# A last stage rebuilt on TensorE products, two orders changed in the stage ahead of the main loop, and one wait moved inside the loop

## The chip, the cores and the metric
The kernel runs on one core of a Trainium2 chip. The core has TensorE (PE, matrix products into PSUM), VectorE (DVE), ScalarE (ACT), GpSimd (POOL) and SyncE (SP, which issues the DMA transfers); each has its own instruction stream and they meet only at semaphores. The metric is the device time of one execution in microseconds.

## The reference: what is computed
Two blocks in a row on four sequences of 1024 tokens with 128 features. First a chunked memory layer, of which only the end matters here:

```python
out = retrieved @ Wo.T
out = out * jax.lax.rsqrt(jnp.mean(out * out, -1, keepdims=True) + EPS) * norm_g
gate = hidden @ gW.T + gb
return out * gate
```

Then, between layer norms with residual additions, six layers of windowed attention and a gated feed-forward network (16 heads of 64, window 32). At the very end each token's 128 features are centred by their mean and divided by the square root of their variance plus 1e-5, and the residual that was kept before the six layers is added.

## The kernel before
Tokens are worked on in 32 "windows"; a window is 128 tokens, 32 from each of the four sequences, with 128 features. Four windows make a group of 128x512 numbers, so the stages outside the main loop run over 8 groups.

**The output stage** (`output`, L1474 to L1711) runs ahead of the main loop. For each group i, PE makes the gate and the output products, ACT copies the gate and squares the output (`begin(i)`, L1585 to L1593), DVE multiplies them (L1668), sums (L1670), centres (L1672) and sums the squares (L1674); ACT squares the centred numbers with running sums (`squared`, L1576) and makes the reciprocal root by Ln and Exp (`rstd`, L1581, L1583). POOL scales (L1621), subtracts from the residual (L1625, giving `x_made`) and, for i of 2 and more, scales one layer's feed-forward weights (L1634). The group before, i-1, then goes through a second norm ("mid"): DVE sums and centres it (L1680, L1684), ACT squares it and makes its root, DVE scales it (L1699), PE turns it (L1564) in iteration i+1 for the group i-2 of that iteration, and DVE (L1705) and ACT (L1614) place the halves in `XS`. Every engine's order is written out by hand and is followed strictly. In ACT's order one iteration is: squares of gated i, squares and root of mid i-1, root of gated i, `begin(i+1)`, placing of i-3. In DVE's it is: the four gated operations of i, the two mid operations of i-1, `gated_v` of i (L1692, which waits for the squares of gated i), scaling of mid i-1 (which waits for its root), placing of i-3. In iteration 1, PE makes 72 small bias products (L1554) ahead of the products of group 2.

**The main loop** (`stream`, L290 to L794) is a software pipeline over 192 tiles (6 layers of 32 windows), 186 of them in a hardware loop. On PE, iteration n waits for Wo and makes the output projection of tile n-4 (L431), waits for values, and turns the probabilities of n-3 (L414). Much later comes the centring product (L516) and then

```python
                if here(n, l):
                    pe.wait_ge(wqkv_in, loaded(n))
                    wait(pe, "x_copied", n, l)
```

(L519, L520) ahead of the projections (L402). `loaded(n)` is worked out in registers. The weights it waits for are loaded about a layer ahead.

**The last stage** (`finish`, L249 to L287, and `layer_norm`, L134 to L246) follows the loop. `XS` holds features 0 to 63 of a token in one column and features 64 to 127 one column further on. DVE gathers each window by two copies (L270, L271), PE turns it (L280), ACT copies four turned windows to SBUF (L286). After a block boundary `layer_norm` sums, scales the sum, centres (L207 to L209), ACT squares (L190), DVE sums (L214), ACT makes the root (L178, L180), DVE scales (L219), POOL adds the residual (L239), SP loads the residual two groups ahead (L168) and stores each group (L171, L173).

Of the kernel before, what the change touches and what calls it, by code (L numbers as in the profile page):

```python
# [15 lines left out]
ALU = mybir.AluOpType  # L16
# [232 lines left out]
def finish(nc, e):  # L249


    XS, ident, R0, R2 = (e[k] for k in ("XS", "ident", "R0", "R2"))
    DIM, NW, WIN = (e[k] for k in ("DIM", "NW", "WIN"))
    G = 4
    GROUPS = NW // G
    with ExitStack() as ctx:
        X = ctx.enter_context(nc.sbuf_tensor("X", [P, NW * DIM], F32))
        x_tile = ctx.enter_context(nc.sbuf_tensor("x_tile", [P, 2, P], F32))
        gathered = nc.alloc_semaphore("f_gathered")
        t_mm = nc.alloc_semaphore("f_mm")  # L260
        t_ev = nc.alloc_semaphore("f_ev")
        banks = [R0[:, 0:512], R0[:, 512:1024], R2[:, 0:512], R2[:, 512:1024]]
        with nc.Block() as block:
            @block.vector
            def _(dve):
                for w in range(NW):
                    if w >= 2:
                        dve.wait_ge(t_mm, w - 1)
                    xv = x_tile[:, w % 2, :].rearrange("p (b i) -> p b i", i=WIN)
                    dve.tensor_copy(xv[0:64], lower(XS, w)).then_inc(gathered, 1)  # L270
                    dve.tensor_copy(xv[64:128], upper(XS, w)).then_inc(gathered, 1)  # L271

            @block.tensor
            def _(pe):
                for w in range(NW):
                    g, j = w // G, w % G
                    if j == 0 and g >= 4:
                        pe.wait_ge(t_ev, g - 3)
                    pe.wait_ge(gathered, 2 * w + 2)
                    pe.transpose(banks[g % 4][:, j * P:(j + 1) * P], x_tile[:, w % 2, :], ident[:, :]).then_inc(t_mm, 1)  # L280

            @block.scalar
            def _(act):
                for g in range(GROUPS):
                    act.wait_ge(t_mm, G * (g + 1))
                    act.activation(X[:, g * G * DIM:(g + 1) * G * DIM], banks[g % 4][:, :], ACT.Copy).then_inc(t_ev, 1)  # L286
        layer_norm(nc, dict(DIM=DIM, NW=NW, out=e["out"], x_ready=None), X, e["x_mid"], "last")  # L287


def stream(nc, e):  # L290
# [12 lines left out]
    with ExitStack() as ctx:  # L303
# [78 lines left out]
        def here(t, loop):  # L382

            return loop or 0 <= t < TILES
# [6 lines left out]
        def loaded(t):  # L391

            return layer(t) * 16 + 16

        @block.tensor
        def _(pe):
# [28 lines left out]
            def body(n, par, l=None):  # L425
                if here(n - 4, l):
                    pe.wait_ge(wo_in, loaded(n - 4))
                    free(l, ("activations_made", n - 6))
                    wait(pe, "attn_in_sbuf", n - 4, l)
                    for p in range(PAIRS):  # L430
                        mm = pe.matmul(b6[:, 384:512], wo[:, p * DIM:(p + 1) * DIM], attn_out_t[:, p, :],  # L431
                                       start=(p == 0), stop=(p == PAIRS - 1))
                    mm.then_inc(s["attn_projected"], 1)
                if here(n - 3, l):
                    pe.wait_ge(s["values_by_key"], (n - 2) * (16 * 2 * B))
                if here(n - 2, l) and par == 0:
# [79 lines left out]
                    pe.matmul(b7[:, 0:P], center[:, :], MS[:, :, bass.ds(window(n - 4) * WIN, WIN)],  # L516
                              start=True, stop=True).then_inc(s["mid_centred"], 1)
                if here(n, l):
                    pe.wait_ge(wqkv_in, loaded(n))  # L519
                    wait(pe, "x_copied", n, l)  # L520
                    if not here(n - 3, l):
                        free(l, ("q_in_sbuf", n - 2), ("q_normed", n - 1))
                    project(n, par, 0, R0, "queries_made")
# [950 lines left out]
def output(nc, e):  # L1474
# [14 lines left out]
    with ExitStack() as ctx:  # L1489
# [78 lines left out]
        def _(act):  # L1568
# [29 lines left out]
            for i in range(GROUPS + 3):  # L1598
                if i < GROUPS:
                    act.wait_ge(s["gated_centred"], i + 1)  # L1600
                    squared(gated[i % 2], gated_unused, gated_var, i, "gated_squared")
                if 0 <= i - 1 < GROUPS:
                    act.wait_ge(s["mid_centred"], i)
                    squared(mid[(i - 1) % 2], mid_unused, mid_var, i - 1, "mid_squared")
                    rstd(mid_var, mid_log, mid_scale, i - 1, "mid_squared", "mid_logged", "mid_rstd", mid_eps)
                if i < GROUPS:
                    rstd(gated_v, gated_log, gated_scale, i, "gated_v_made", "gated_logged", "gated_rstd", out_eps)
                if i + 1 < GROUPS:
                    begin(i + 1)
                g = i - 3  # L1610
                if 0 <= g < GROUPS:
                    act.wait_ge(s["transposed"], g + 1)
                    dst = XS[64:128, :, g * G * WIN + 1:(g + 1) * G * WIN + 1].rearrange("p b (w i) -> p w b i", w=G)
                    act.activation(dst, spread(TURNED[g % 2], slice(64, 128)), ACT.Copy).then_inc(s["upper_placed"], 1)  # L1614
# [24 lines left out]
        def _(dve):  # L1639
# [20 lines left out]
            for i in range(GROUPS + 3):  # L1660
# [13 lines left out]
                    dve.tensor_reduce(out_squares[:, g, :], w3(squares[r]), AX.X, ALU.add).then_inc(s["out_summed"], 1)  # L1674
                if g == 0:
                    masks()
                g = i - 1
                if 0 <= g < GROUPS:
                    dve.wait_ge(s["x_made"], g + 1)
                    dve.tensor_reduce(mid_sum[:, g, :], w3(xg(g)), AX.X, ALU.add).then_inc(s["x_summed"], 1)  # L1680
                    if g >= 2:
                        dve.wait_ge(s["mid_squared"], g - 1)
                    dve.wait_ge(s["x_summed"], g + 1)
                    dve.scalar_tensor_tensor(out=w3(mid[g % 2]), in0=bc(mid_sum, g), scalar=1.0 / DIM, in1=w3(xg(g)),  # L1684
                                             op0=ALU.mult, op1=ALU.subtract).then_inc(s["mid_centred"], 1)
                g = i
                if g < GROUPS:

# [4 lines left out]
                                             op0=ALU.mult, op1=ALU.add).then_inc(s["gated_v_made"], 1)  # L1693
                g = i - 1
                if 0 <= g < GROUPS:
                    if g >= 2:
                        dve.wait_ge(s["transposed"], g - 1)
                    dve.wait_ge(s["mid_rstd"], g + 1)
                    dve.scalar_tensor_tensor(out=w3(mid_normed[g % 2]), in0=w3(mid[g % 2]), scalar=-1.0, in1=bc(mid_scale, g),  # L1699
                                             op0=ALU.mult, op1=ALU.mult).then_inc(s["mid_made"], 1)  # L1700
                g = i - 3
                if 0 <= g < GROUPS:
                    dve.wait_ge(s["transposed"], g + 1)
                    dst = XS[0:64, :, g * G * WIN:(g + 1) * G * WIN].rearrange("p b (w i) -> p w b i", w=G)
                    dve.tensor_copy(dst, spread(TURNED[g % 2], slice(0, 64))).then_inc(s["lower_placed"], 1)  # L1705
# [98 lines left out]
```

## Time and profile before
| | |
|---|---|
| time before, median of 3 | 3442.37 us (3438.62 to 3443.03) |
| the profiled execution's own time | 3446.39 us |
| its span | 3444.6 us |
| PE, DVE, ACT, POOL busy, share of the span | 94%, 74%, 77%, 86% |
| main loop, from about 316 to about 3394 us of the span | |
| last stage, from 3394.8 us to the end | 49.8 us |

The span runs from the first to the last recorded instruction; some 2 us of the execution's time lie around it. Busy shares say little about a stage by themselves: an engine that is busy may be waiting in a chain, and an idle one may cost nothing.

### The profile page before, as it was taken

What the parts mean: (1) busy time and instruction counts of PE and PEld (TensorE: products, weight loads), DVE (VectorE), ACT (ScalarE), POOL (GpSimd) and SP (SyncE); (2) the same over time, 40 slices, a digit from 0 to 9 for tenths busy, and PEclk for the clock granted to TensorE, in tenths of its full rate; (3) what the DMA queues carried; (4) which work ended last, traced back from release to release, by engine and by line L of the source; (5) the groups of instructions that cost most, each with busy time, mean ns of one, the idle gap of its engine ahead of it and who ended that gap; (6) DMA issues with size and microseconds to landing.
All of it is one profiled execution on the core that took longest, in us unless ns stands there. A gap on an engine that the chain in (4) does not pass through costs nothing. (4 is left out here: it accounts for less than half of the span.)

```text
span 3444.6 us, 176715 instructions
## 1 busy us (share of the span) xinstructions
PE 3236.4 (94%) x74436; PEld 2429.2 (71%) x74436; DVE 2553.1 (74%) x4323; ACT 2661.5 (77%) x4315; POOL 2975.1 (86%) x1748
## 2 busy tenths in 40 slices
PE   4684899999999999999999999999999999999994
PEld 2463577777777777777777777777777777777773
DVE  6555577777777777777777777777777777777766
ACT  4444578888888888888888888888888888888873
POOL 1335789999999999999999999999999999999981
PEclk9556899999999999999999999999999999999996
DMA  0300111111211111211112111112111112111111
GB/s 28 119 7 25 46 30 32 36 31 37 71 37 30 37 30 46 62 37 30 37 30 62 46 36 31 36 32 73 35 34 33 34 34 55 34 33 35 32 32 55
DMA packets 96151, 137.78 MB, mean 40 GB/s; under 512 B 31840, under 2 KB 41312, under 8 KB 94816
## 3 DMA queue, kind: packets, MB, share of 16 engines
q1 hardware_dynamic: 95520, 136.98, 15.5%
q8 instruction: 37, 0.61, 0.1%
q14 instruction: 18, 0.15, 0.0%
q10 hardware_dynamic: 576, 0.05, 0.0%
HBM read 28.66 MB, written 4.19 MB: 10 GB/s over the span
## 5 line engine op out<-in xcount | busy, mean ns | idle before, releaser
L402 PE MATMUL R<-wqkv,xt 128*128 (+1 forms) x2304 | 1064.8, 599 | 13.2 <-POOL xt L720 13.2
L402 PEld LDWEIGHTS R<-wqkv,xt 128*128 128x128 f32 x2304 | 412.7, 192 | 391.3 <-issue 383.2
L742 POOL TENSOR_TENSOR rotated_q<-normed_q,scaled_tables 128x1024 f32<-128x1024 f32 x192 | 453.8, 2363 | 150.1 <-PE R L414 141.3
L744 POOL TENSOR_TENSOR normed_q<-normed_q,scaled_tables 128x1024 f32<-128x1024 f32 x192 | 455.0, 2370 | 15.1
L728 POOL TENSOR_TENSOR normed_k<-normed_k,scaled_tables 128x1024 f32<-128x1024 f32 x192 | 455.4, 2372 | 0.0
L737 POOL TENSOR_TENSOR rotated_k<-rotated_k,normed_k 128x1024 f32<-128x1024 f32 x192 | 454.2, 2366 | 0.1
L726 POOL TENSOR_TENSOR rotated_q<-rotated_q,normed_q 128x1024 f32<-128x1024 f32 x192 | 452.8, 2358 | 0.0
L724 POOL TENSOR_TENSOR rotated_k<-normed_k,scaled_tables 128x1024 f32<-128x1024 f32 x192 | 452.8, 2358 | 0.0
L431 PEld LDWEIGHTS b<-attn_out_t,wo 128*128 128x128 f32 x3072 | 376.2, 193 | 93.2 <-issue 93.2
L584 ACT ACTIVATE probs_t<-R 128x1024 f32<-128x1024 f32 x192 | 196.5, 1024 | 264.7 <-PE R L414 264.7
L431 PE MATMUL b<-attn_out_t,wo 128*128 128x128 f32 x3072 | 377.6, 277 | 2.1 <-issue 2.1
L694 DVE TENSOR_REDUCE row_max<-R 128x16 f32<-128x1024 f32 x192 | 235.1, 1224 | 160.9 <-PE R L502 154.3
L502 PE MATMUL R<-keys_t,queries_t 64*32 64x64 f32 x24576 | 335.6, 227 | 10.0 <-issue 10.0
L704 DVE SCALAR_TENSOR_TENSOR activated<-b,b1c,gate_gelu 128x128 f32<-128x128 f32 x576 | 166.6, 345 | 237.4 <-PE b L527 237.4
L502 PEld LDWEIGHTS R<-keys_t,queries_t 64*32 64x32 f32 x24576 | 292.4, 105 | 65.6 <-issue 54.9
L482 PE MATMUL R<-values_ring,probs_t 64*32 64x64 f32 x24576 | 286.6, 226 | 5.7 <-issue 5.4
L558 ACT ACTIVATE q_squares<-R 128x1024 f32<-128x1024 f32 x192 | 196.5, 1023 | 117.6 <-PE R L402 117.6
L687 DVE TENSOR_TENSOR attn_out<-R,inv_prob_sum 128x1024 f32<-128x1024 f32 x192 | 235.0, 1224 | 53.1 <-PE R L482 53.0
L482 PEld LDWEIGHTS R<-values_ring,probs_t 64*32 64x32 f32 x24576 | 254.9, 105 | 19.4 <-issue 6.3
L603 ACT ACT_TABLE_LOAD x192 | 246.3, 1283 | 3.4
L596 ACT ACT_TABLE_LOAD x192 | 246.3, 1283 | 3.4
L633 DVE TENSOR_REDUCE q_sums<-q_squares 128x16 f32<-128x1024 f32 x192 | 232.0, 1208 | 20.5 <-ACT q_squares L558 20.5
(272 smaller groups left out, 6773.6 us busy)
## 6 DMA issues: line engine op xcount, KB each, us to landing
values_ring<-values_raw SPq DMA_DIRECT2D x1536, 64.0 KB
wqkv<-in_Wqkv SPq DMA_DIRECT2D x6, 1536.0 KB, 6.8
MS<-in_hidden SPq DMA_DIRECT2D x2, 2048.0 KB, 8.5
wo<-in_Wo SPq DMA_DIRECT2D x6, 512.0 KB, 4.0
keys_t<-in_zeros SPq DMA_DIRECT2D x5, 512.0 KB, 4.2
w<-in_W SPq DMA_DIRECT2D x1, 2304.0 KB, 14.0
tab<-in_rotary SPq DMA_DIRECT2D x1, 2048.0 KB, 16.6
x_mid<-MS SPq DMA_DIRECT2D x8, 256.0 KB, 2.0
```

The lines of the kernel that those rows point to most:

```text
L402: mm = pe.matmul(region[:, 512 * h:512 * h + 512], x_tile[:, par, :], wf[:, bass.ds(o, 512)], start=True, stop=True)
L431: mm = pe.matmul(b6[:, 384:512], wo[:, p * DIM:(p + 1) * DIM], attn_out_t[:, p, :], start=(p == 0), stop=(p == PAIRS - 1))
L482: mm = pe.matmul(R0[t, o:o + DH], probs_t[q, p, t], values_ring[q, b, p * DH:(p + 1) * DH], start=True, stop=True)
L502: mm = pe.matmul(R4[t, a * HS + p * K2:a * HS + (p + 1) * K2], queries_t[q, p, t], keys_t[q, :, p, t], start=False, stop=True, skip_group_ ...
L596: act.preload_act_table_set(GELU)
L603: act.preload_act_table_set(LN_EXP)
L724: pool.tensor_tensor(Q4(rotated_k[:, :]), swapped(normed_k[:, :]), table(tp, 3), ALU.mult).then_inc(s["k_sin"], 1)
L726: pool.tensor_tensor(rotated_q[:, :], rotated_q[:, :], normed_q[:, :], ALU.add).then_inc(s["q_rotated"], 1)
L728: pool.tensor_tensor(Q4(normed_k[:, :]), Q4(normed_k[:, :]), table(tp, 2), ALU.mult).then_inc(s["k_cos"], 1)
L737: pool.tensor_tensor(rotated_k[:, :], rotated_k[:, :], normed_k[:, :], ALU.add).then_inc(s["k_rotated"], 1)
L742: pool.tensor_tensor(Q4(rotated_q[:, :]), swapped(normed_q[:, :]), table(par, 1), ALU.mult).then_inc(s["q_sin"], 1)
L744: pool.tensor_tensor(Q4(normed_q[:, :]), Q4(normed_q[:, :]), table(par, 0), ALU.mult).then_inc(s["q_cos"], 1)
```

## The change
There are three parts. (1) `finish` no longer gathers, turns and calls `layer_norm`. PE multiplies `XS` slices, as stationary operands of 64 rows and 32 columns, by the halves of the centring matrix (`center`, identity minus 1/128), so that turning and centring are one product that lands in PSUM; ACT squares it there, DVE sums and then scales it out of PSUM, POOL adds the residual, all in one block. All residual loads are issued at the start. `release` clears the semaphores and has a barrier. (2) In `output` ACT makes the root of gated i and `begin(i+1)` ahead of the squares and root of mid i-1; DVE places i-3 and makes `gated_v` of i ahead of the mid operations of i-1. (3) In the loop the wait for `wqkv_in` moves from ahead of the projections to behind the Wo products.

```diff
 def finish(nc, e):
+        X = sb("last_x", [P, GROUPS, N])
+        residual = sb("last_residual", [P, GROUPS, N])
+        squares = sb("last_squares", [P, 2, N])
...
+        @block.sync
+        def _(sp):
+            for g in range(GROUPS):
+                sp.dma_start(residual[:, g, :], x_mid[:, g * N:(g + 1) * N]).then_inc(s["residual_in"], 16)
+            for g in range(GROUPS):
+                sp.wait_ge(s["done"], g + 1)
+                sp.dma_start(out[:, g * N:(g + 1) * N], X[:, g, :]).then_inc(s["stored"], 16)
+            sp.wait_ge(s["stored"], 16 * GROUPS)
+        @block.tensor
+        def _(pe):
+            def add(g, half, shift, sig):
+                for j in range(G):
+                    o = (G * g + j) * WIN + shift
+                    for b in range(P // WIN):
+                        mm = pe.matmul(banks[g % 4][b * WIN:(b + 1) * WIN, j * DIM:(j + 1) * DIM], XS[half, b, o:o + WIN], center[half, :],
+                                       start=shift == 0 and j == 0, stop=shift == 1, skip_group_check=True)
+                mm.then_inc(s[sig], 1)
+            for g in range(GROUPS + 1):
+                if g < GROUPS:
+                    if g >= 4:
+                        pe.wait_ge(s["scaled"], g - 3)
+                    add(g, slice(0, 64), 0, "lower_made")
+                if g >= 1:
+                    pe.wait_ge(s["lower_made"], g)
+                    add(g - 1, slice(64, 128), 1, "centred")
+        @block.scalar
+        def _(act):
+            def rstd(g):
+                act.wait_ge(s["summed"], g + 1)
+                act.activation(last_log[:, g, :], last_var[:, g, :], ACT.Ln, bias=last_eps[:, 0:1], scale=1.0 / DIM).then_inc(s["logged"], 1)
+                act.wait_ge(s["logged"], g + 1)
+                act.activation(last_scale[:, g, :], last_log[:, g, :], ACT.Exp, scale=-0.5).then_inc(s["rstd"], 1)
...
+            for g in range(GROUPS):
+                if g >= 2:
+                    act.wait_ge(s["summed"], g - 1)
+                act.wait_ge(s["centred"], g + 1)
+                act.activation(squares[:, g % 2, :], banks[g % 4], ACT.Square).then_inc(s["squared"], 1)
+                if g >= 1:
+                    rstd(g - 1)
+            rstd(GROUPS - 1)
+        @block.vector
+        def _(dve):
+            dve.memset(last_eps[:, :], 1e-5).then_inc(s["eps_ready"], 1)
+            for g in range(GROUPS + 1):
+                if g < GROUPS:
+                    dve.wait_ge(s["squared"], g + 1)
+                    dve.tensor_reduce(last_var[:, g, :], w3(squares[:, g % 2, :]), AX.X, ALU.add).then_inc(s["summed"], 1)
+                if g >= 1:
+                    dve.wait_ge(s["rstd"], g)
+                    dve.tensor_tensor(w3(X[:, g - 1, :]), w3(banks[(g - 1) % 4]), last_scale[:, g - 1, :].unsqueeze(2).to_broadcast([P, G, DIM]),
+                                      ALU.mult).then_inc(s["scaled"], 1)
+        @block.gpsimd
+        def _(pool):
+            for g in range(GROUPS):
+                if g == 0:
+                    pool.wait_ge(s["residual_in"], 16 * GROUPS)
+                pool.wait_ge(s["scaled"], g + 1)
+                pool.tensor_tensor(X[:, g, :], X[:, g, :], residual[:, g, :], ALU.add).then_inc(s["done"], 1)
+    release(nc, s)
...
@@ stream, PE
                     mm.then_inc(s["attn_projected"], 1)
+                if here(n, l):
+                    pe.wait_ge(wqkv_in, loaded(n))
                 if here(n - 3, l):
                     pe.wait_ge(s["values_by_key"], (n - 2) * (16 * 2 * B))
...
                 if here(n, l):
-                    pe.wait_ge(wqkv_in, loaded(n))
                     wait(pe, "x_copied", n, l)
@@ output, ACT
                     squared(gated[i % 2], gated_unused, gated_var, i, "gated_squared")
+                    rstd(gated_v, gated_log, gated_scale, i, "gated_v_made", "gated_logged", "gated_rstd", out_eps)
+                if i + 1 < GROUPS:
+                    begin(i + 1)
                 if 0 <= i - 1 < GROUPS:
                     act.wait_ge(s["mid_centred"], i)
                     squared(mid[(i - 1) % 2], mid_unused, mid_var, i - 1, "mid_squared")
                     rstd(mid_var, mid_log, mid_scale, i - 1, "mid_squared", "mid_logged", "mid_rstd", mid_eps)
-                if i < GROUPS:
-                    rstd(gated_v, gated_log, gated_scale, i, "gated_v_made", "gated_logged", "gated_rstd", out_eps)
-                if i + 1 < GROUPS:
-                    begin(i + 1)
@@ output, DVE: the placing of i-3 and gated_v of i now stand here, ahead of the two mid operations of i-1
+                g = i - 3
+                if 0 <= g < GROUPS:
+                    dve.wait_ge(s["transposed"], g + 1)
+                    dst = XS[0:64, :, g * G * WIN:(g + 1) * G * WIN].rearrange("p b (w i) -> p w b i", w=G)
+                    dve.tensor_copy(dst, spread(TURNED[g % 2], slice(0, 64))).then_inc(s["lower_placed"], 1)
+                g = i
+                if g < GROUPS:
+                    dve.wait_ge(s["out_summed"], g + 1)
+                    dve.wait_ge(s["gated_squared"], g + 1)
+                    dve.scalar_tensor_tensor(out=gated_v[:, g, :], in0=out_squares[:, g, :], scalar=1e-5, in1=gated_var[:, g, :],
+                                             op0=ALU.mult, op1=ALU.add).then_inc(s["gated_v_made"], 1)
```

## Rows read from the trace of the kernel before

**Rows 1.** Stretch, length; busy us of PE, PEld, DVE, ACT, POOL; clock; DMA; GB/s.
```profile
330.00:3330.00 3000.00, 2975.60 (x70430) 2245.26 (x70431) 2291.05 (x3587) 2455.97 (x3779) 2844.16 (x1525) 0.99 0.16 39
3394.80:3413.20 18.40, 14.96 (x32) 5.83 (x32) 14.20 (x64) 4.81 (x9) 0.00 (x0) 0.50 0.00 0
```

**Rows 2.** Timeline of the end: start us, us, engine, line.
```profile
3440.91 1.26 POOL L239 TENSOR_TENSOR X<-X,last_res 128x512 f32<-128x512 f32 x1 [1.08 <-DMA last_res<-x_mid]
```

**Rows 3.** Groups of instructions by line, last stage: busy us, mean ns | idle before.
```profile
L214 DVE TENSOR_REDUCE last_va<-last_sq 128x4 f32<-128x512 f32 x8 | 5.4, 679 | 0.0
```

**Rows 4.** Timeline, PE, output stage: its first product and two runs of small products.
```profile
227.72 2.05 PE L1533 MATMUL pair<-gate_bias,ones 128*128 128x512 f32 x2 [2.06 <-DVE gate_bias L1646]
...
231.40 1.62 PE L1546 MATMUL bank<-woT,RT 32*32 32x128 f32 x32
...
234.89 1.07 PE L1546 MATMUL pair<-woT,RT 32*32 32x128 f32 x32
```

**Rows 5.** The product line alone, shortest, median and longest ns of one.
```profile
L1546 PE MATMUL pair<-woT,RT x128: 267/268/418, 234.9 to 290.5; 32*32 32x128 f32 x128
```

**Rows 6.** The page's DMA issues: the load of all hidden states.
```profile
MS<-in_hidden SPq DMA_DIRECT2D x2, 2048.0 KB, 8.5
```

**Rows 7.** Timeline of one iteration (i of 6) of the output stage.
```profile
285.24 0.69 DVE L1668 TENSOR_TENSOR big<-bank,big 128x512 f32<-128x512 f32 x1 [0.28 <-ACT big L1593]
...
285.79 0.66 PE L1564 MATMUL pair<-ident,big 128*128 128x128 f32 x4 [3.51 <-ACT XS L1614]
...
286.60 2.21 POOL L1634 TENSOR_SCALAR w<-w,lng 128x768 f32<-128x768 f32 x1
286.69 1.35 DVE L1672 SCALAR_TENSOR_TENSOR big<-o_gated_sum,big 128x512 f32<-128x512 f32 x1
...
288.95 1.85 PE L1546 MATMUL pair<-woT,RT 32*32 32x128 f32 x32
...
289.94 0.15 DVE L1692 SCALAR_TENSOR_TENSOR o_gated_v<-o_out_squares,o_gated_var 128x4 f32<-128x4 f32 x1
290.06 0.31 ACT L1576 ACTIVATE big<-big 128x128 f32<-128x128 f32 x1 [0.70 <-DVE big L1684]
...
291.37 0.30 ACT L1581 ACTIVATE o_mid_log<-o_mid_var,mid_eps 128x4 f32<-128x4 f32 x1
...
292.00 0.69 DVE L1699 SCALAR_TENSOR_TENSOR big<-big,o_mid_scale 128x512 f32<-128x512 f32 x1 [1.91 <-ACT o_mid_scale L1583]
...
292.35 0.60 ACT L1589 ACTIVATE big<-pair 128x512 f32<-128x512 f32 x1
292.41 1.19 POOL L1621 TENSOR_TENSOR big<-big,o_gated_scale 128x512 f32<-128x512 f32 x1 [3.61 <-ACT o_gated_scale L1583]
...
293.57 0.69 DVE L1668 TENSOR_TENSOR big<-pair,big 128x512 f32<-128x512 f32 x1 [0.28 <-ACT big L1593]
```

**Rows 8.** Timeline, ends of the output stage's second iteration and of the stage.
```profile
254.27 0.69 DVE L1668 TENSOR_TENSOR big<-bank,big 128x512 f32<-128x512 f32 x1 [6.37 <-ACT big L1593]
...
309.26 0.68 DVE L1705 COPY XS<-pair 64x512 f32<-64x512 f32 x1 [0.63 <-PE pair L1564]
```

**Rows 9.** PE's sequencer: register work of the moved wait; L409 from 2090 to 2126 us.
```profile
L519 PEldq FUSED_REGOPS  x186: 75/77/77, 427.4 to 3324.4; - x186
...
L409 PEldq EVENT_SEMAPHORE  x9: 51/51/1978, 2090.2 to 2121.4; - x9
```

**Rows 10.** Timeline, PE, around the wait's old place.
```profile
2100.48 0.94 PE L455 MATMUL b<-activated,w 128*128 128x128 f32 x6
2101.25 0.83 PE L464 MATMUL b<-normed_mid,w_now 128*128 128x128 f32 x6
...
2104.39 1.73 PE L502 MATMUL R<-keys_t,queries_t 64*32 64x64 f32 x128
...
2106.70 0.49 PE L516 MATMUL b<-MS,center 128*128 x2
2107.03 1.45 PE L402 MATMUL R<-wqkv,xt 128*128 x3
```

More of the change, by code:

```diff
@@ L249, in finish @@
 def finish(nc, e):
-    XS, ident, R0, R2 = (e[k] for k in ("XS", "ident", "R0", "R2"))
+    XS, center, R0, R2, x_mid, out = (e[k] for k in ("XS", "center", "R0", "R2", "x_mid", "out"))
     DIM, NW, WIN = (e[k] for k in ("DIM", "NW", "WIN"))
@@ L255, in finish @@
     GROUPS = NW // G
+    N = G * DIM
     with ExitStack() as ctx:
[L257 to L261, printed above, removed]
-        banks = [R0[:, 0:512], R0[:, 512:1024], R2[:, 0:512], R2[:, 512:1024]]
[L263 to L286, printed above, removed]
@@ L287, in finish, with sb @@
-        layer_norm(nc, dict(DIM=DIM, NW=NW, out=e["out"], x_ready=None), X, e["x_mid"], "last")
+        def sb(name, shape, dt=F32):
+            return ctx.enter_context(nc.sbuf_tensor(name, shape, dt))
+        X = sb("last_x", [P, GROUPS, N])
+        residual = sb("last_residual", [P, GROUPS, N])
+        squares = sb("last_squares", [P, 2, N])
+        last_var, last_log, last_scale = (sb("last_" + n, [P, GROUPS, G]) for n in ("var", "log", "scale"))
+        last_eps = sb("last_eps", [P, 1])
@@ new lines, in finish @@
+        names = "eps_ready residual_in lower_made centred squared summed logged rstd scaled done stored".split()
+        s = {n: nc.alloc_semaphore("f_" + n) for n in names}
+        banks = [R0[:, 0:512], R0[:, 512:1024], R2[:, 0:512], R2[:, 512:1024]]
+        block = ctx.enter_context(nc.Block())
+        w3 = lambda t: t.rearrange("p (w n) -> p w n", n=DIM)
+        @block.sync
[6 more added lines that the diff above has]
+            sp.wait_ge(s["stored"], 16 * GROUPS)
@@ new lines, in _ @@
+        @block.scalar
[5 more added lines that the diff above has]
+                act.activation(last_scale[:, g, :], last_log[:, g, :], ACT.Exp, scale=-0.5).then_inc(s["rstd"], 1)
+            act.preload_act_table_set(LN_EXP)
+            act.wait_ge(s["eps_ready"], 1)
+            for g in range(GROUPS):
[6 more added lines that the diff above has]
+            rstd(GROUPS - 1)
@@ L1685, in _ @@
                                              op0=ALU.mult, op1=ALU.subtract).then_inc(s["mid_centred"], 1)
-                g = i
-                if g < GROUPS:
-                    dve.wait_ge(s["out_summed"], g + 1)
-                    dve.wait_ge(s["gated_squared"], g + 1)
-                    dve.scalar_tensor_tensor(out=gated_v[:, g, :], in0=out_squares[:, g, :], scalar=1e-5, in1=gated_var[:, g, :],
-                                             op0=ALU.mult, op1=ALU.add).then_inc(s["gated_v_made"], 1)
                 g = i - 1
@@ L1700, in _ @@
                                              op0=ALU.mult, op1=ALU.mult).then_inc(s["mid_made"], 1)
[L1701 to L1705, printed above, removed]
             dve.wait_ge(s["biases_made"], 1)
```

## The prediction, made before the result was known
> **What bounds the kernel now.** I read the page first, then the stretches by windows, the chain of waits that ended last, and the timelines of the three places that the change touches. The main loop is 3000 of the 3444.6 us in its undisturbed part, and there PE is busy for 2975.6 of them at a granted clock of 0.99, the 2.4 GHz level [rows 1]. PE's own pace sets the loop; POOL comes next with 2844 us. The output stage ahead of the loop is bound by no engine but by a chain of small steps between ACT and DVE [rows 7]. The last stage has two halves one after the other: the gather, where DVE's 64 copies take 14.2 of 18.4 us and the clock has fallen to 0.50, 1.2 GHz [rows 1], and the norm, which ends with POOL's add at 3442.17 [rows 2]. From there to the span's end at 3444.6 are 2.4 us of storing. So the stage takes 49.8 us from 3394.8, and either half can be won where the engines that carry it are relieved.
>
> **The last stage.** All 64 copies, 32 transposes, 8 copies by ACT, one block boundary and DVE's sum, scale and centring per group go. What is added is PE work: per group 16 products for each half, and the compiler issues each 32-bit product as two instructions, so 32 per half and 16 halves. The trace of before has no product of 64x32 by 128 columns. The nearest row is L1546 (32x32 by 128 columns, the same 32 instructions for 16 products): 1.07 us when fast, 1.62 when partly slow [rows 4]. One instruction lasts 0.27 us [rows 5], so 31 steps take 0.80: 26 ns each, against about 110 ns for a product of 128 columns that has the whole array (0.77 minus 0.33 for the four instructions by which L455's run is longer than L516's, [rows 10]). Four column tiles thus run side by side. The loop's L502 has 64x32 tiles like the new ones: 128 instructions in 1.73 us, 13 ns for 64 columns [rows 10], so 26 ns for 128. I take 0.84 us for a half at 2.4 GHz and twice that, 1.68, at 1.2. If tiles that share the same 64 rows did not overlap it would be up to 3.4 us a half (a rival).
>
> The clock starts low: 0.50 through the gather [rows 1]. In the output stage it rose between the slow run at 231.4 and the fast one at 234.9 [rows 4], some 5 us after PE had begun at 227.7. With 5 us at the low level: three halves (lower 0, lower 1, upper 0) by 3399.95, 0.25 of latency, group 0 centred at 3400.2, and two halves per group afterwards: group 1 at 3401.8, group 2 at 3403.5. Four banks are in turn, so group g+4 waits for the scaling of g. That comes 2.1 us after group g+1 is centred (ACT's order has the squares of g+1 ahead of the root of g): squares 0.60 by L1589, scaling 0.69 by L1668, both out of PSUM [rows 7], sum 0.68 [rows 3], and handovers. Writing it out, group 3 is centred at 3405.9, 4 at 3407.5, 5 at 3409.9, 6 at 3411.6, 7 at 3412.4. Behind group 7, squares, sum, root, scaling and the queues before them take 3.3 us to 3415.7. POOL's adds take 1.26 each [rows 2] and are three deep by then: the last ends at 3417.6. Storing is 2.4 as before, `release` with its barrier I put at 0.5 (nothing, to 1.0). The stage ends at 3420.6: **24.0 us gained**. The eight residual loads are 2 MB; a load of that size lands 8.5 us after its issue [rows 6], at about 3403.5, ahead of the first scaling at 3403.9, and POOL has time to catch up. ACT's table load and the memset lie under the first three halves. Bounds: a clock that never rises gives 16 halves of 1.68, group 7 centred at 3422.2, and some 6.3 of tail and `release`, 3429.0, 15.6 us gained; a clock high from the start gains 26.5.
>
> **The output stage.** Nothing is removed; the order on ACT and DVE changes, and it costs. Before, from one gated product (L1668) to the next is 8.33 us in the iteration shown [rows 7] and 39.3 for the five from 254.27 to 293.57 [rows 7, 8], 7.9 on average. It ran squares of gated, mid squares, both roots, `begin`, next product, while DVE scaled mid and placed beside it. Now `begin(i+1)` stands ahead of the mid squares, but DVE still does the scaling of mid i-1, which waits for the mid root, ahead of the next product. So all are in one row. From the product at 0: sum and centring end at 2.1 (1.45 to L1672's start, then 0.69), squares of gated end at 3.5 (1.31, from 290.06 to 291.37), `gated_v` 0.15 and handovers to 3.8, the root to 4.3. PE is now late: its transposes of i-2 can start only when DVE has scaled that group, at 0.1, and the output products end 5.0 us behind the transposes' start (285.79 to 290.80, [rows 7]); before, that was covered. So ACT's square in `begin` ends at 0.1 + 5.0 + 0.7 = 5.8. Mid squares and root up to L1699's start take 1.94 (290.06 to 292.00), L1699 0.69: the period is 8.5 us.
>
> Two collisions come on top. POOL's L1621 starts at 4.4, right behind the gated root (before, 0.06 us behind L1589, which follows that root), just when DVE wants its mid centring (both operands in SBUF): delay up to 0.5 behind ACT's other work. And POOL's weight scaling L1634, 2.2 us, starts near 7 to 7.7 and lies over L1699. Before, it lay over L1672, which took 1.35 in place of 0.69 when POOL had begun 0.1 us earlier [rows 7]; that 0.66 I take for L1699. The period is then 8.5 to 9.6; I take 9.1, since the tie at 4.4 may fall either way. Five periods: 45.5 against 39.3, **6.2 us lost** (3.1 to 8.6). Iteration 1 has its own loss: ACT now waits in `begin(2)` for PE's products behind the 72 bias products, until 254.1, and only then does mid 0: 1.94 + 0.69 from there puts the product of group 2 at 256.7 in place of 254.27 [rows 8], **2.4 lost**. Behind the last gated product 16.4 us passed before (293.57 to 309.94, [rows 7, 8]). Now POOL gets group 7 2.8 us earlier (4.4 against 7.2 us behind the gated product), but mid 6 and then mid 7 go through the same chain: 15.6, **0.8 gained** (0 to 2). The stage loses 7.8 us (3.5 to 11).
>
> The Trainium skill speaks against this part: "SBUF — State Buffer", section "Who interferes with whom", says that a DVE instruction with two SBUF inputs and a GpSimd instruction that reads SBUF exclude each other for the whole instruction. The trace has L1672 lose 0.66 of L1634's 2.2 us and not all [rows 7]; by the page the sum would have L1699 wait until L1634 ends.
>
> **The moved wait.** It never holds anything up, its data lie there a layer ahead; what moves is its register work, 77 ns in each of 186 iterations, 14.3 us in all [rows 9]. At the old place it is hidden: from L516's start to L402's are 0.33 us for two instructions, 0.11 more than their pace; but L455 to L464 has the same 0.11 more, 0.77 for six, with no register work there [rows 10]. At the new place the sequencer is ahead of PE: it then waits up to 1.98 us at L409 for the next operands [rows 9], and 77 ns go under that. What would be late if that cover were gone are the transposes of the probabilities and all behind them on PE. So 0, with bounds of 14.3 us gained (it set L402's start) and 24 lost (77 ns and a semaphore instruction of 51 ns, [rows 9], both exposed).
>
> **The sum.** Against its own span: 3444.6 - 24.0 + 7.8 + 0 = 3428.4, with the 1.8 us outside it 3430.2. The profiled execution is 4.0 above the median of the runs; 3442.4 - 16.2 = **3426 us**, 0.47% faster.
>
> **The rivals.**
> - The clock stays at 1.2 GHz through the last stage (short stalls for banks keep it there). For it: it fell to 0.50 in the gather. Against: the rise in rows 4 under the same kind of small products. 8.4 more: 3434.
> - L1699 is shut out until L1634 ends, as the page would have it: period 10.5 in place of 9.1, 7 more: 3433. Against it, L1672's 1.35.
> - The output stage hardly loses: ties fall well and the chain costs only the first 2.4 and 3.1, less 2.0 in the tail: 4.3 less: 3422.
> - The old place did cost: register work set L402's start, 14.3 less: 3412.
> - The new place costs: 14.3 to 24 more, 3440 to 3450, no change or near it.
> - The other side: column tiles that share 64 rows do not overlap. A half takes 32 x 107 ns = 3.4 us, 16 of them 54.8, group 7 centred at 3450, the stage ends 12 us later than before, and with the output stage's loss it is 3462. It decides from about 68 ns per instruction for a loss at all, 82 ns for one beyond the noise. Against it: 13 ns in L502.
>
> **How the numbers follow.** Chances: forecast 0.56, low clock 0.13, full exclusion 0.10, small loss 0.07, old place 0.05, new place 0.05, no overlap 0.04. A measurement of this kernel tells some 0.2%, 6.9 us, from no change. Faster by more, under 3435.5: the forecast, small loss and old place whole, 0.9 of full exclusion, 0.8 of low clock, less a little for several small misses together, 0.87; within 0.2%, 0.08; slower 0.05. The likeliest case by its own bounds (output stage 3.5 to 11, last stage 22 to 26) reaches 3419 to 3431; with low clock and full exclusion the range is 3416 to 3435.
>
> **What would show it.** In the new profile: L1546-like runs of the centring products of some 0.84 us per half from about 3400, first centred group near 5.4 us into the stage, stage of 25 to 26 us; a period of the gated product of 8.5 to 9.6 and a first product of group 2 that begins 2.4 us later; DVE's L1699 longer than 0.69; the loop's period still 15.66 us (427.4 to 3324.4 in 185 steps, [rows 9]) with L516 to the projections 0.33. The prediction is wrong if the loop's period moves by even 0.04 us, if a half takes over 2 us, or if DVE gets its product ahead of the mid scaling after all.

## The result and the profile after

The changed kernel takes 3418.78 us (median of 4, 3415.34 to 3422.59) against 3441.11 for the kernel before (4 runs beside it, 3438.62 to 3443.03): ratio 0.9936, interval 0.9919 to 0.9953. That is 22.3 us or 0.64% faster; 3426 was forecast, with 3416 to 3435 as the range. The profiled execution took 3419.44 us with a span of 3415.9.

The last stage first. Stretches of it: length, busy us of PE, PEld, DVE, ACT, POOL, clock, DMA share, GB/s, as in [rows 1]:

```profile
3392.80:3397.00 4.20, 4.20 (x210) 4.20 (x214) 0.74 (x2) 2.35 (x4) 0.00 (x0) 1.00 0.71 219
3397.00:3403.00 6.00, 3.77 (x156) 2.97 (x142) 3.67 (x6) 3.01 (x11) 0.70 (x1) 1.00 0.63 203
3403.00:3413.20 10.20, 4.07 (x160) 3.54 (x160) 5.82 (x10) 3.89 (x14) 9.20 (x8) 0.79 0.48 180
```

The same stage in the timelines of PE, then ACT's first squares, then POOL, whose end answers to [rows 2]:

```profile
3392.80 4.82 PE L289 MATMUL R<-center,XS 64*32 64x128 f32 x224 [1.08 <-PEq L356]
3398.58 0.62 PE L289 MATMUL R<-center,XS 64*32 64x128 f32 x11 [0.96 <-DVE last_x L330]
3399.80 2.53 PE L289 MATMUL R<-center,XS 64*32 64x128 f32 x117 [0.60 <-issue]
3403.23 3.23 PE L289 MATMUL R<-center,XS 64*32 64x128 f32 x139 [0.90 <-DVE last_x L330]
3407.53 0.85 PE L289 MATMUL R<-center,XS 64*32 64x128 f32 x21 [1.07 <-issue]
...
3395.36 0.60 ACT L316 ACTIVATE last_squares<-R 128x512 f32<-128x512 f32 x1 [1.32 <-PE R L289]
...
3402.30 7.42 POOL L339 TENSOR_TENSOR last_x<-last_x,last_residual 128x512 f32<-128x512 f32 x6 [53.95 <-DMA last_residual<-x_mid]
3410.48 2.48 POOL L339 TENSOR_TENSOR last_x<-last_x,last_residual 128x512 f32<-128x512 f32 x2 [0.76 <-DVE last_x L330]
```

From 3392.80 to the span's end the stage takes 23.1 us against 49.8 before: 26.7 gained. 224 instructions in 4.82 us are 21.5 ns each, so 32 of them, a half, take 0.69 us, and group 0 is squared 2.6 us into the stage. Behind these 224 the picture is another: PE has pauses, of which the trace puts two to "issue", that is, to nothing it can name. POOL starts only when all residuals have landed, 9.5 us in and 4.5 behind the start of the first scaling (3397.84), but has caught up by 3409.72, before its last two adds.

The output stage: DVE's gated product in iterations 0, 2, 3 and 7 and the last placing; between them what DVE and POOL did to each other, ACT's wait for DVE ahead of the mid squares (278.29), and its wait for PE in `begin` (286.14). These answer to [rows 7, 8].

```profile
232.46 0.69 DVE L1721 TENSOR_TENSOR big<-bank,big 128x512 f32<-128x512 f32 x1 [6.00 <-ACT big L1647]
...
255.17 0.68 DVE L1721 TENSOR_TENSOR big<-bank,big 128x512 f32<-128x512 f32 x1
262.42 2.20 POOL L1687 TENSOR_SCALAR w<-w,lng 128x768 f32<-128x768 f32 x1
262.62 1.25 DVE L1757 SCALAR_TENSOR_TENSOR big<-big,o_mid_scale 128x512 f32<-128x512 f32 x1 [2.42 <-ACT o_mid_scale L1637]
263.78 0.68 DVE L1721 TENSOR_TENSOR big<-pair,big 128x512 f32<-128x512 f32 x1
...
278.29 0.31 ACT L1630 ACTIVATE big<-big 128x128 f32<-128x128 f32 x1 [0.30 <-DVE big L1750]
279.36 2.20 POOL L1687 TENSOR_SCALAR w<-w,lng 128x768 f32<-128x768 f32 x1
280.24 0.69 DVE L1757 SCALAR_TENSOR_TENSOR big<-big,o_mid_scale 128x512 f32<-128x512 f32 x1 [1.98 <-ACT o_mid_scale L1637]
285.21 1.04 POOL L1674 TENSOR_TENSOR big<-big,o_gated_scale 128x512 f32<-128x512 f32 x1 [3.65 <-ACT o_gated_scale L1637]
285.26 1.54 DVE L1750 SCALAR_TENSOR_TENSOR big<-o_mid_sum,MS 128x512 f32<-128x512 f32 x1
286.14 0.60 ACT L1647 ACTIVATE big<-bank 128x512 f32<-128x512 f32 x1 [0.39 <-PE bank L1600]
288.77 0.69 DVE L1757 SCALAR_TENSOR_TENSOR big<-big,o_mid_scale 128x512 f32<-128x512 f32 x1 [1.98 <-ACT o_mid_scale L1637]
...
297.92 0.69 DVE L1721 TENSOR_TENSOR big<-pair,big 128x512 f32<-128x512 f32 x1
312.47 0.68 DVE L1734 COPY XS<-pair 64x512 f32<-64x512 f32 x1 [0.67 <-PE pair L1618]
```

The first gated product of the kernel before stands in no row above:

```profile
233.80 0.69 DVE L1668 TENSOR_TENSOR big<-bank,big 128x512 f32<-128x512 f32 x1 [6.18 <-ACT big L1593]
```

Iteration 0 to 2 takes 22.71 us (232.46 to 255.17); the same distance before was 20.47 (233.80 to 254.27): 2.2 lost. The five periods from 255.17 to 297.92 take 42.75, or 8.55 each, against 39.3 [rows 7, 8]: 3.4 lost. From the last product to the end of the last placing are 15.23, against 16.37: 1.1 gained. The stage loses 4.5 us.

In the loop the moved wait's register work is at its new place, 186 times from 416.2 to 3314.5: 15.67 us a tile against 15.66 [rows 9]. From L571, the old L516, to the projections are 0.34 us, against 0.33 in [rows 10]:

```profile
L488 PEldq FUSED_REGOPS  x186: 78/80/84, 416.2 to 3314.5; - x186
```
```profile
2106.78 0.49 PE L571 MATMUL b<-MS,center 128*128 x2
2107.12 1.88 PE L455 MATMUL R<-wqkv,xt 128*128 x4
```

The three places give -26.7 + 4.5 + 0 = -22.2, and the medians differ by 22.3. That they agree so well is partly chance, as the experiments show. The two spans differ by 28.7: 1.3 more ahead of the first gated product, and 5.2 in the loop, if that is taken from the start of the last placing to the last stage (3085.6 us before, 3080.3 after). In the other profiled executions of this study, but for the wait eightfold at its old place, that stretch had 3074.5 to 3080.9 us, with the wait at either place; only the kernel before's own had 3085.6. With them the spans add up (26.7 - 4.5 + 1.3 + 5.2 = 28.7), and so do the two profiled executions: 26.95 us apart, since 3.5 us of the changed one lie outside its span against 1.8 before.

### The profile page after: what moved, and what is told of

It reads as the page before. It is cut to its first block and busy times, and to the rows that moved or that the text cites. A ratio compares the mean times of both kernels' runs of the same rounds, so it can differ in the third digit from the quotient of the medians.

```text
span 3415.9 us, 177568 instructions
## 1 busy us (share of the span) xinstructions
PE 3229.6 (95%) x74916; PEld 2431.0 (71%) x74916; DVE 2528.0 (74%) x4235; ACT 2656.7 (78%) x4307; POOL 2975.3 (87%) x1748
## 3 DMA queue, kind: packets, MB, share of 16 engines
q1 hardware_dynamic: 95520, 136.98, 15.6%
```

## Experiments

**Each part alone.** Three kernels take one part each from the changed kernel: all of `finish`; all of `output`; the one wait in `stream`.

> Only the rebuilt last stage, everything else as before. Theory (the three parts add up, each in its own stage): the trace of the changed kernel shows the stage 26.7 us shorter (23.1 against 49.8), so 26 to 27 us faster, ratio about 0.9922. Rival (the last stage drew part of its gain from the other two parts, or the profiled pair overstates it): under 23 us.

> Only the two orders in the output stage. Theory: 4.5 us slower (2.2 in iteration 1, 5 periods of 8.55 against 7.86, 1.1 won behind the last gated product), ratio 1.0013. The prediction on record had 7.8. Rival (the stage is slower but its loss is made good in the loop's start): no change in the time.

> Only the moved wait. Theory (its 77 ns of register work lie under cover at both places): 0 within 1.5 us, and 15.61 us from tile to tile as before. Rival (the 4.9 us by which loop, its start and its drain were shorter in the changed kernel's trace come from this move): 4 to 5 us faster, ratio 0.9987.

Measured: the last stage alone 3418.12 us against 3440.36, ratio 0.9935 (0.9921 to 0.9949), 22.2 gained, less than the 26 to 27 expected; the time is the rival's, under 23. The output stage alone 3444.02, ratio 1.0010 (1.0000 to 1.0021), some 3.5 lost where 4.5 was expected, which lies in the interval; its trace has the same periods (255.42 to 298.17 is 42.75). The wait alone 3439.73, ratio 0.9998 (0.9989 to 1.0007): nothing, and the rival that it was worth 4 to 5 us fell.

Why was the last stage alone worth less than in the trace of the changed kernel? The medians of the parts add up to 19 and not 22, which their intervals (6 to 10 us wide) do not tell apart; and the part's own trace shows one reason why 26.7 was too much. Windows, then PE:

```profile
3379.00:3382.40 3.40, 1.32 (x9) 1.03 (x9) 1.57 (x5) 0.40 (x2) 0.00 (x0) 0.71 0.00 0
3382.40:3389.50 7.10, 7.02 (x224) 6.69 (x224) 1.34 (x3) 2.82 (x5) 0.00 (x0) 0.66 0.77 231
```
```profile
3382.39 7.03 PE L289 MATMUL R<-center,XS 64*32 64x128 f32 x224 [1.08 <-PEq L356]
3390.36 0.62 PE L289 MATMUL R<-center,XS 64*32 64x128 f32 x10 [0.95 <-DVE last_x L330]
3393.30 9.11 PE L289 MATMUL R<-center,XS 64*32 64x128 f32 x278 [2.32 <-issue]
```

In this execution the clock was already below full in the drain of the loop, and the same 224 instructions took 7.03 us in place of 4.82. The stage took 27.9 us (3382.4 to 3410.3). Of the seven profiled executions that begin the stage with these products, three began it at 1.00 (stages of 23.1, 23.4 and 23.1 us) and four below. So part of the gain depends on the level at which the drain hands the clock over, and that differs between executions of one and the same loop.

**ACT's order and DVE's order apart.** Both kernels keep the rest as before.

```diff
 act_order_alone:  ACT: squares i, root i, begin(i+1), mid squares and root i-1, placing   DVE as before
 dve_order_alone:  DVE: gated i, placing i-3, gated_v i, mid sum and centring, mid scaling  ACT as before
```

> Only ACT's new order in the output stage, with DVE's order as before, so that DVE centres mid before gated_v and does not meet POOL's L1621 there. Theory (the chain through DVE's mid scaling, and PE that starts late behind it, set the period; the collision at the mid centring costs at most 0.3): period 8.5 to 8.7 us, 2.2 us lost in iteration 1, the whole 4 to 6 us slower. Rival (the collision L1750 with POOL, 0.85 us, is what costs): period near 7.9 and the whole 2 to 3 us slower.

> The kernel before, with DVE's new order in the output stage and ACT's old one. If the chain through both engines is the cost: the mid centring now stands behind gated_v, and so behind ACT's squares of gated; ACT then idles until it is done, and mid squares, both roots and begin follow: 2.1 + 1.35 + 0.25 + 1.4 + 1.3 + 1.1 + 1.2 + 0.3, a period of about 9.0 in place of 7.86, 5.7 us more over five periods, 3446 to 3449 in all. Rival: ACT's order alone carries the whole cost and DVE's is free: period 7.9, 3440 to 3442.

Measured: ACT's order alone 3447.04, ratio 1.0022 (1.0013 to 1.0031), 6.7 to 7.6 us lost, more than the 4 to 6 expected; DVE's alone 3444.28, ratio 1.0013 (1.0004 to 1.0022), 4.7 lost, less than the 5.7; both together 3.5. In the first no mid centring is blocked (0.69 each time), and yet the periods are 9.15 and 9.16, and 10.17 in one at the low clock, not the rival's 7.9: the collision at the mid centring isn't what makes ACT's order slow. Two things stand in the line there, and not in the changed kernel: DVE's placing between the mid scaling and the next product, 0.60, and POOL's weight scaling, which now holds the mid scaling up (0.95 in place of 0.69):

```profile
291.28 0.95 DVE L1698 SCALAR_TENSOR_TENSOR big<-big,o_mid_scale 128x512 f32<-128x512 f32 x1 [3.50 <-ACT o_mid_scale L1583]
292.15 0.67 DVE L1704 COPY XS<-pair 64x512 f32<-64x512 f32 x1
292.75 0.67 DVE L1667 TENSOR_TENSOR big<-bank,big 128x512 f32<-128x512 f32 x1
```

In the second the last two periods are 9.31 (278.92, 288.23, 297.54), a little over the 9.0 expected: ACT waits 1.69 us for the mid centring behind `gated_v`. By the traces, with the same three distances as above, the stage loses 7.6 us with ACT's order alone, 5.4 with DVE's alone and 4.5 with both. The times put them in the same order, but their intervals overlap, and that of both together reaches down to no loss.

**The wait eightfold, at the old and at the new place.**

```diff
                 if here(n, l):
-                    pe.wait_ge(wqkv_in, loaded(n))
+                    pe.wait_ge(wqkv_in, loaded(n))      # eight times
```

> The kernel before with the wait for the projection weights repeated eight times at its old place (seven more, each with its register work of 77 ns and a wait). Theory (the old place has little cover: PE's sequencer reaches it some 0.1 to 0.2 us ahead of the products): most of 7 x 0.1 us in each of 186 iterations comes out, 70 to 130 us slower. Rival (much cover there too): under 20 us slower.

> The wait at its new place, eight times over. Theory (the sequencer is ahead of PE there and then waits up to 1.98 us for the probabilities): 8 x 0.1 us hide in nearly all iterations, under 10 us slower than before. Rival (no cover): 100 us and more slower, as at the old place.

Measured: at the old place 3503.72 against 3440.11, ratio 1.0190 (1.0170 to 1.0211), 64 us, a little under the 70 to 130 expected; at the new place 3438.16, ratio 0.9999 (0.9989 to 1.0010), as expected. The trace doesn't have eight times the register work: at both places it is there once, and behind it four semaphore instructions that start some 0.11 us apart, here the first and the last of them at the old place:

```profile
L519 PEldq FUSED_REGOPS  x186: 75/77/77, 425.6 to 3384.2; - x186
...
L523 PEldq EVENT_SEMAPHORE  x187: 51/51/51, 309.7 to 3384.4; - x187
...
L526 PEldq EVENT_SEMAPHORE  x192: 51/51/51, 310.0 to 3384.7; - x192
```

They make some 0.43 us an iteration, of which 64 / 186 = 0.34 come out, 49 ns for each added wait. Ahead of the projections the gap of [rows 10] grows from 0.33 to 0.59 us:

```profile
2090.80 0.49 PE L516 MATMUL b<-MS,center 128*128 x2
2091.39 1.98 PE L402 MATMUL R<-wqkv,xt 128*128 x4
```

So the old place has cover for one wait and some 0.1 us more (an estimate: 0.43 less 0.34), the new place for at least eight.

**What sets the last stage's pace.** Two kernels go on from the last stage alone: eight PSUM banks in place of four, so that no product waits for a scaling; and then also a semaphore for each residual load, so that POOL's first add waits for its own 256 KB only.

```diff
-                    if g >= 4:
-                        pe.wait_ge(s["scaled"], g - 3)
...
-                if g == 0:
-                    pool.wait_ge(s["residual_in"], 16 * GROUPS)
+                pool.wait_ge(s["residual_in%d" % g], 16)
```

> The last stage rebuilt as in the change, nothing else of it, with eight PSUM banks in place of four, so that no group's products wait for an earlier group's scaling. Theory (the four banks set the pace of 3.7 us for two groups, but POOL, whose first add waits for all residuals until 9.5 us into the stage and whose eight adds take 1.24 each, is the next bound): only 0.5 to 1 us faster than the rebuilt stage alone, stage 22.2 to 22.6 us against 23.1. Rival (the banks are the only bound): 4 us faster.

> The last stage alone, with eight banks and one semaphore for each residual load, so that POOL's first add waits for its own load only. Theory (banks and the common residual wait hide each other; with both gone ACT and DVE, 1.25 us for a group, set the pace): stage 18.5 to 19.5 us, 4 us shorter than with four banks and the common wait, 30 us faster than before, ratio 0.991. Rival (loads land late one by one and POOL stays bound by them): under 2 us shorter.

Measured: 3414.46 with eight banks, ratio 0.9931 (0.9918 to 0.9944), a stage of 23.4 us; 3412.67 with both, ratio 0.9928 (0.9915 to 0.9941), a stage of 25.8, in an execution that began it at a clock of about 0.5. Neither stage came out as expected (22.2 to 22.6 and 18.5 to 19.5), and the intervals overlap that of the last stage alone. No product waits for a bank now, and PE pauses all the same (eight banks; PE, the small runs between left out):

```profile
3385.64 4.98 PE L289 MATMUL R<-center,XS 64*32 64x128 f32 x234 [1.08 <-PEq L354]
3392.92 2.32 PE L289 MATMUL R<-center,XS 64*32 64x128 f32 x110 [2.29 <-issue]
...
3396.65 0.53 PE L289 MATMUL b<-center,XS 64*32 64x128 f32 x11 [1.02 <-issue]
...
3400.65 0.85 PE L289 MATMUL b<-center,XS 64*32 64x128 f32 x22 [1.07 <-issue]
```

Counted, the pauses stand behind instruction 234, 362 and 490 of 512; in the changed kernel two of them are there as well (224 + 11 = 235, and 22 before the end), and a bank's wait covers the other. That suggested a new theory: PE runs out of instructions, since this stage is written out in full and has no loop. Two kernels test it, both from eight banks.

```diff
 no_residual
-                sp.dma_start(residual[:, g, :], x_mid[:, g * N:(g + 1) * N]).then_inc(s["residual_in"], 16)
-                pool.tensor_tensor(X[:, g, :], X[:, g, :], residual[:, g, :], ALU.add)
+                pool.tensor_tensor(X[:, g, :], X[:, g, :], X[:, g, :], ALU.add)
 lower_twice
+                    add(g, slice(0, 64), 0, None)
                     add(g, slice(0, 64), 0, "lower_made")
```

> As banks8, with each lower half's products issued twice (the second overwrites the first; nothing is left out): 768 product instructions in place of 512. Theory (instructions come in at about 30 ns each behind the 234th, with a pause every 128): five pauses, behind instruction 234, 362, 490, 618 and 746, and the products end 256 x 30 ns = 7.7 us later, stage of 31 us. Rival (the pauses belong to moments of the stage, such as the loads): three pauses as before, not at these counts, products end 256 x 21.5 ns = 5.5 us later, stage of 29 us.

> As banks8, but the eight residual loads are left out, and POOL adds the scaled numbers to themselves (the residual is not added). Theory: TensorE's pauses of 2.3, 1.0 and 1.1 us behind its 234th, 362nd and 490th product instruction are waits for instructions, and the first is longer because the residual loads fill the DMA engines then: without them it falls to about 1.0, products end 1.2 us earlier, and POOL's adds no longer pile up: stage of 20.5 to 21.5 us in place of 23.4 where the clock is high, 3411 to 3412. Rival: the first pause has nothing to do with the loads and stays 2.3; only POOL gets earlier, stage of 22.2.

With the lower halves twice, 3417.86 in one run, and a stage of 33.4 us that began at the low clock:

```profile
3381.00:3391.00 10.00, 9.51 (x206) 9.48 (x210) 0.91 (x3) 1.88 (x2) 0.00 (x0) 0.50 0.67 212
3391.00:3400.00 9.00, 8.56 (x337) 8.07 (x332) 3.94 (x6) 2.96 (x9) 2.85 (x3) 0.87 0.14 51
```
```profile
3381.49 17.17 PE L289 MATMUL R<-center,XS 64*32 64x128 f32 x490 [1.08 <-PEq L356]
3399.10 1.12 PE L289 MATMUL R<-center,XS 64*32 64x128 f32 x46 [0.44 <-issue]
```

The first pause is behind instruction 490 and is short, 0.44; two more follow behind 618 and 746 (0.80 and 0.61; 22 instructions are left, as before). The places are those of the count, as the theory has it, and 618 and 746 do not exist in the other kernels. But at 234 and 362 nothing stands, which I had not expected: at 1.2 GHz PE took 9.5 us for its first 206 instructions, 46 ns each, and did not overrun its supply. The expected lengthening of 7.7 us can't be read from this trace, since its clock differs.

Without the residual (it isn't loaded, and POOL adds the scaled numbers to themselves), 3409.75, ratio 0.9919 (0.9904 to 0.9934), and a stage of 22.8 us that began at 0.50, so that the 20.5 to 21.5 expected at a high clock can't be judged:

```profile
3381.60:3386.00 4.40, 4.39 (x110) 4.34 (x114) 0.06 (x1) 1.26 (x1) 0.00 (x0) 0.50 0.02 6
```

Instruction 234 is passed some 7 us into the stage with no pause at all; the later pauses remain (0.74 and 1.35). The kernel with both changes passed it 7.8 us in, from the same low clock but beside its loads, and paused 2.09 us. The first pause is 2.09 to 2.32 us in three kernels that have the loads and 1.19 in the next kernel, which has them too; the kernel with the lower halves twice has them and no pause there.

The trace has more on the theory than PE's rows: the packets of the instruction queue, 16 KB each. Over the stage, with 512 and with 768 product instructions:

```profile
q8 instruction: 3, 0.05, 1.1%
...
q8 instruction: 5, 0.08, 1.0%
```

That is two packets more for 256 instructions more. In the five kernels with eight banks (the next one among them) PE pauses 13 times behind instruction 234, 362, 490, 618 or 746, and each time the next product starts 1.1 to 1.6 us behind the end of such a packet: with eight banks alone, a packet from 3390.07 to 3391.61, and the product at 3392.92. Where nothing stands behind 234 it is as close: instruction 235 starts 1.3 us behind the packet's end with the lower halves twice, 1.4 without the residual. So PE does wait for its instructions. And the packet that instruction 235 waits for starts 1.3 to 4.5 us behind instruction 106 in the six kernels that load the residual, and 0.5 us behind it in the one that doesn't. Three of the six began the stage at the low clock as that one did (2.7, 3.4 and 4.5 us), so the clock alone isn't the reason: the loads delay the packet, as far as one profile without them shows it.

**A third order.** In both orders so far DVE's next product stands in line behind its mid scaling. This kernel, from the one with both changes of the last stage, has ACT's new order and moves the scaling behind the next gated operations; PE turns one group later.

```diff
 DVE, behind the four gated operations of i
+                g = i - 2
+                    dve.wait_ge(s["mid_rstd"], g + 1)
+                    dve.scalar_tensor_tensor(out=w3(mid_normed[g % 2]), in0=w3(mid[g % 2]), scalar=-1.0, in1=bc(mid_scale, g), ...)
 PE, behind the products of i
-                g = i - 2
+                g = i - 3
```

> The kernel before with its last stage from the changed kernel, eight banks and a semaphore per residual load (as in the run both, 3412.67), and a third order in the output stage: ACT's as in the changed kernel, but DVE scales mid of i-2 behind the four gated operations of i, and PE turns the group i-3 behind the products of i. My theory (in both orders so far DVE's product waits in line behind its mid scaling, which waits for ACT's mid root) gives: the chain from product to product is sum and centring 2.1, squares 1.35, gated_v and root 0.9, begin 1.2, handovers 0.4, so 6.0 to 6.5 us in place of 7.86 (before) and 8.53 (changed); five periods 31 to 32 in place of 39.3, and behind the last product 13 to 14 us in place of 16.4. 9 to 11 us less than the run both: 3402 to 3404. Rival: POOL sets the pace or excludes DVE (1.04 + 1.59 + 2.20 us of POOL in every period beside two-input operations of DVE): periods of 7.2 or more, 3408 to 3412.

Measured: 3405.92 (3401.22 to 3408.13), ratio 0.9906 (0.9891 to 0.9922). That is between the 3402 to 3404 expected and the rival's 3408 to 3412. It beats the kernel before by some 33 us, and the changed kernel, by their ratios (0.9906 and 0.9936), by some 10. Its gated products:

```profile
254.18 0.69 DVE L1718 TENSOR_TENSOR big<-bank,big 128x512 f32<-128x512 f32 x1 [8.02 <-ACT big L1644]
...
286.10 0.68 DVE L1718 TENSOR_TENSOR big<-pair,big 128x512 f32<-128x512 f32 x1
...
301.42 0.68 DVE L1738 COPY XS<-pair 64x512 f32<-64x512 f32 x1 [0.68 <-PE pair L1615]
```

The five periods from 254.18 to 286.10 take 31.92, as expected (31 to 32), 7.4 less than before; but behind the last product 16.0 pass, not 13 to 14. Now DVE has no idle time left between 272.79 and 279.44: it is the bound, with 6.65 us a period, of which POOL's exclusions take 1.36 (0.85 of the mid centring, 0.51 here):

```profile
273.98 2.21 POOL L1684 TENSOR_SCALAR w<-w,lng 128x768 f32<-128x768 f32 x1
...
274.22 1.20 DVE L1722 SCALAR_TENSOR_TENSOR big<-o_gated_sum,big 128x512 f32<-128x512 f32 x1
```

## Why the prediction was right

The time lay in the range, but the gain was forecast 6 us too small: 2.7 in the last stage and 3.3 in the output stage, by the traces.

- **The last stage**: 24.0 forecast, 26.7 in the trace, 22.2 as the median of the kernel that has only this part. The terms: a half 0.84, measured 0.69; 5 us of low clock at the start, measured none in this execution, but low in four of the other six, so the assumption was wrong for this trace and not far off for the median. The first group was squared 2.6 us in, not centred 5.4 us in. The stage of 23.1 lies at the end that I had given to a clock high from the start (26.5 gained).
- Right in sum, wrong in working: I had the waits for four banks set the pace. They fill the gaps, but without them the stage is as long (23.4). The products end 15.6 us in, 512 instructions at 30 ns, because of pauses at fixed counts. My working had no such term; halves that ran faster than I had put them, and the clock, made up for it. That is luck.
- "A load of that size lands 8.5 us after its issue": 9.5 here. The order was wrong: the loads were to land ahead of the first scaling and landed 3.8 us behind its end. I also had POOL three adds behind at the end, and it had caught up by then.
- The bound for a clock that never rises is misadded: 3422.2 and 6.3 make 3428.5, not 3429.0. The 1.8 us outside the span were 3.5 here. `release`, which I put at 0.5, no run measures by itself.
- **The output stage**: 7.8 forecast, 4.5 measured, inside 3.5 to 11. Iteration 1 was right (2.4, measured 2.2), the tail too (0.8 and 1.1), and every period runs through the mid scaling as forecast: 8.53 from one to the next (280.24, 288.77), 8.5 without collisions. The mis-sized step is "that 0.66 I take for L1699", with a period of 9.1: L1757 takes 0.69, since POOL's weight scaling began 0.88 earlier; only the first one met it (1.25 at 262.62). The tie at the mid centring fell to POOL (1.54 in place of 0.69). In the iteration at 285.26, where PE's products ran slow, that costs 0.06 at most: it ends at 286.80, and ACT is busy in `begin` until 286.74. Where they ran fast, ACT waits 0.30 us for it (278.29, and again at 295.37), so there it is the collision, and not PE, that makes the 8.53. That the two come out alike is luck.
- The Trainium skill, "SBUF — State Buffer", section "Who interferes with whom", calls the ports that VectorE and GpSimd share an exclusive lock; by that L1757 would have waited until L1687 ends, at 281.56. No run shows that; it started at 280.24 and took its 0.69. Beside POOL's tensor_tensor the trace nearly agrees: L1750 ends 0.55 behind L1674, so if its 0.69 is counted back it got going 0.14 ahead of that end.
- **The moved wait**: 0 forecast, 0 measured, alone and eightfold.
- **The rivals**: the low clock is real in some executions. With it the stage is 2.6 (25.75 against 23.13: one last stage, in the kernel with both changes of it and in the one with the third order) to 4.8 us longer (27.9 against 23.1), not 8.4, and part of that is the later instruction packet. The small loss came closest: it had the output stage lose 3.5 where 4.5 was measured. Full exclusion, either place of the wait, and column tiles without overlap are ruled out.

## What to carry to other kernels

When two engines work for each other in a written-out order, write the whole ring down, from one product to the next, through both orders: moving work forward on one engine gains nothing while the other keeps the late step in line ahead of its next early one. Here the step to move was DVE's mid scaling, with PE's turning one group later, and that took the period from 8.55 to 6.38 us. Where PE's work is some 20 ns an instruction and written out in full, count instructions as a cost of their own: waits taken away around them may only uncover pauses. Ask also what a stage's big loads do in its first microseconds.

## What the runs showed of the hardware

- Products with 64 rows and 32 columns, four column places side by side, run at 21.5 ns an instruction for 128 columns at 2.4 GHz, and at 40 to 46 ns at 1.2 GHz.
- In straight-line code PE stopped for 0.4 to 2.3 us behind instruction 234 and every 128 further (362, 490, 618, 746), each with its weight load, wherever it had run faster than about 30 ns each (128 in 3.73 us, from 3392.92 to 3396.65). It went on 1.1 to 1.6 us behind the end of a 16 KB packet of the instruction queue in all 13 pauses of the kernels with eight banks. Why PE needs these 1.1 to 1.6 us, and how the loads delay the packet, no run shows.
- POOL's scaling of 128x768 by a column (2.20 us) holds a two-input DVE operation up for only about its first 0.75 us. If the 0.69 that the operation takes alone is counted back from its end, DVE got going 0.75 behind POOL's start in [rows 7], 0.76 at 262.42 and 0.75 at 273.98. POOL's tensor_tensor (1.04 us) holds it for some 0.9, nearly to the end.
- A wait that is met costs PE nothing where its sequencer is ahead; where it had no cover, seven more cost 0.34 us, 49 ns each.
- The clock at the end of one and the same loop was 1.00 in some executions and as low as 0.50 in others.
